# A state space stage rebuilt: shared banks, quadratics for the polynomial, two Silu blocks, and D times x on TensorE

**Trace summary.** The page is one execution under the profiler, slowest core; times in us unless marked ns, Lnnn a source line. Parts: engine busy times, 40 slices in busy tenths (PEclk is TensorE's granted clock), DMA queues, the critical chain, the costliest instruction groups (busy, mean ns, idle before and its releaser), DMA issues. The chain is left out here.

```text
span 3348.1 us, 49628 instructions
## 1 busy us (share of the span) xinstructions
PE 2475.0 (74%) x17670; PEld 1227.2 (37%) x17678; DVE 2246.2 (67%) x4538; ACT 1495.1 (45%) x2911; POOL 1146.9 (34%) x1172
## 2 busy tenths in 40 slices
PE   3999997784888885656467777767525937989986
PEld 1333333442444443546322222222214922333334
DVE  4888867884667663642388878888642247888844
ACT  1787771120455562323244543444311214777752
POOL 3222204442212101332345555555573433232001
PEclk9999997776799996768778776777757967999988
DMA  5121100001112111007500000000016932222000
GB/s 164 33 39 22 38 1 0 1 1 19 32 34 46 26 25 57 22 23 263 169 0 0 0 1 0 0 0 0 6 34 199 314 102 42 40 37 35 21 4 23
DMA packets 129159, 157.04 MB, mean 47 GB/s; under 512 B 18001, under 2 KB 110289, under 8 KB 128305
## 3 DMA queue, kind: packets, MB, share of 16 engines
q1 hardware_dynamic: 119248, 139.91, 16.0%
q0 software_dynamic: 6592, 13.56, 1.2%
q10 hardware_dynamic: 3072, 0.40, 0.1%
HBM read 95.56 MB, written 25.59 MB: 36 GB/s over the span
## 5 line engine op out<-in xcount | busy, mean ns | idle before, releaser
L422 DVE TENSOR_REDUCE a_mx<-banks 128x1 f32<-128x512 f32 (+3 forms) x1536 | 882.1, 617 | 256.5 <-PE banks L762 125.7
L633 ACT ACTIVATE a_prob<-banks 128x512 f32<-128x512 f32 (+3 forms) x1536 | 774.1, 545 | 381.2 <-PE banks L785 160.8
L785 PE MATMUL banks<-a_Qs,a_Ks 64*128 64x512 bf16 (+3 forms) x1536 | 511.9, 366 | 49.0 <-ACT a_prob L633 42.1
L762 PE MATMUL banks<-a_Ks,a_Qs 63*128 63x512 bf16 (+3 forms) x1536 | 503.4, 375 | 46.9 <-DVE a_mx L422 32.8
L813 PE MATMUL banks<-a_prob,a_vaug 128*32 128x256 f32 (+2 forms) x5632 | 444.4, 388 | 0.8 <-ACT a_prob L633 0.5
L2062 PE MATMUL banks<-m_hc,kc 128*128 128x512 f32 x512 | 341.5, 767 | 117.7 <-POOL m_hc L1938 98.8
L1938 POOL TENSOR_TENSOR m_hc<-m_h,m_cs 128x512 f32<-128x512 f32 x256 | 328.0, 1298 | 285.2 <-DVE m_h L1802 275.3
L1985 ACT ACTIVATE banks<-m_dt,acoef 128x512 f32<-128x512 f32 x256 | 175.8, 690 | 297.1 <-DVE m_h L1802 296.8
L1802 DVE TENSOR_TENSOR_SCAN m_h<-banks,m_u 128x512 f32<-128x512 f32 x256 | 301.4, 1208 | 0.0
L762 PEld LDWEIGHTS banks<-a_Ks,a_Qs 63*128 63x128 bf16 x1536 | 126.6, 95 | 408.2 <-DVE a_mx L422 213.4
L1787 DVE TENSOR_TENSOR m_u<-m_dtx,banks 128x1024 f32<-128x1024 f32 x128 | 155.2, 1213 | 105.2 <-PE banks L2043 102.6
(11 more groups left out here) (404 smaller groups left out, 4596.6 us busy)
## 6 DMA issues: line engine op xcount, KB each, us to landing
c_wbuf<-in_w2e SPq DMA_DIRECT2D x71, 512.0 KB
b_wbuf<-in_w1e SPq DMA_DIRECT2D x39, 578.0 KB
a_Ks<-a_parts SPq DMA_DIRECT2D x288, 64.0 KB
a_Qs<-a_parts SPq DMA_DIRECT2D x288, 64.0 KB
rows_in<-in_unused SPq DMA_DIRECT2D x1, 4579.5 KB, 16.8
c_yb<-rows_in SPq DMA_DIRECT2D x71, 64.5 KB
a_mixed_in<-rows_back SPq DMA_DIRECT2D x16, 256.0 KB, 4.0
a_Qs<-a_negm ACTq DMA_DIRECT2D x192, 2.0 KB
```

Source lines behind the costliest of these rows:

```text
L422: dve.tensor_reduce(mx[:, g % 2, col:col + 1], M[:, k % 3, 0:keys[j]], AX.X, ALU.max).then_inc(S("max_read"), 1)
L633: act.activation(prob[:, n % 8, first_query[kt]:T], Sc[:, n % 2, first_query[kt]:T], ACT.Exp, scale=scale).then_inc(S("exped"), 1)
L762: i = pe.matmul(M[:, k % 3, 0:keys[j]], Qs[lo:lo + LAST, b % 4, pair, j * P:(j + 1) * P], Ks[lo:lo + LAST, b % 4, pair, 0:keys[j]], start= ...
L785: i = pe.matmul(Sc[:, n % 2, q0:T], Ks[lo:lo + HALF, b % 4, pair, kt * P:(kt + 1) * P], Qs[lo:lo + HALF, b % 4, pair, q0:T], start=True, s ...
```

**Starting point.**

| | before |
|---|---|
| median of 3 runs | 3344.35 us (3341.31 to 3345.94) |
| the profiled execution's own time | 3349.86 us |
| its span | 3348.1 us |
| granted TensorE clock, mean | 0.833 |
| busy: PE, DVE, ACT, POOL | 2475.0, 2246.2, 1495.1, 1146.9 us |
| state space stage: first load issued, first scan, last scan | 1624.92, 1696.10, 2383.5 us |

**Task.**

```python
xz = x @ W_in
xc, z = jnp.split(xz, 2, axis=-1)
xp = jnp.pad(xc, ((0, 0), (D_CONV - 1, 0), (0, 0)))
xconv = conv_b
for k in range(D_CONV):
    xconv = xconv + xp[:, k:k + Ll, :] * conv_w[:, k]
xs = jax.nn.silu(xconv)
A = -jnp.exp(A_log)
x_dbl = xs @ W_x
d_raw = x_dbl[..., :1]
Bp = x_dbl[..., 1:1 + D_STATE]
Cp = x_dbl[..., 1 + D_STATE:]
delta = jax.nn.softplus(d_raw * w_dt + b_dt)

def step(h, inp):
    dt, b, c, xt = inp
    At = jnp.exp(dt[..., None] * A)
    h = At * h + (dt * xt)[..., None] * b[:, None, :]
    y = jnp.einsum('bdn,bn->bd', h, c)
    return (h, y)
...
y = jnp.swapaxes(ys, 0, 1) + xs * D
y = y * jax.nn.silu(z)
return y @ W_out
```

**Change tried.**

- The polynomial of degree nine is written as a product: exp(-|v|) times four quadratics, each a square by ACT (with a shift) plus a constant, multiplied up by DVE. The roots come from numpy when the program is built. exp(-|v|) now lies in SBUF, no longer in PSUM.
- B and C spreads share two banks in turn: B of step k in bank k % 2, C of step k in the other, and B of step k+1 there once ACT has copied C. B of a step is issued during the step before.
- The four Silu of a batch stand in two blocks of two.
- The "end" parts of all eight batches stand early in the stage (before: four of them there, four between the steps); their scaling is done by ACT.
- D times x is a matmul with a diagonal matrix that starts the sum over states; ACT then copies the sums out of PSUM (before: two DVE operations did both).
- The last subtraction for G moves from DVE to POOL. The places in the order (LEAD and the yields) are set anew.

The diff, cut to its core:

```diff
+ROOTS = [r for r in np.roots(LOG1P[::-1]) if r.imag > 0]
+LEADS = [LOG1P[-1]] + [1.0] * (len(ROOTS) - 1)
+QUADS = [(c ** 0.5, -(c ** 0.5) * r.real, c * r.imag ** 2) for c, r in zip(LEADS, ROOTS)]
...
-            STEP, LEAD = 4.0, 66.0
+            STEP, LEAD = 4.0, 70.0
+            POLY, SOFT = (53.5, 55.5, 56.8, 58.9), 60.2
...
+                skip = room("skip", [P, NCH, P])
+                sq, shift = room("sq", [P, NQ, NCH, T]), room("shift", [P, NQ])
...
-                Y, Bs, Cs, A, X = flat[:, 0:2, :], flat[:, 2, :], flat[:, 3, :], flat[:, 4:6, :], flat[:, 6:8, :]
+                Y, R, A, X = flat[:, 0:2, :], flat[:, 2:4, :], flat[:, 4:6, :], flat[:, 6:8, :]
...
-                        dve.tensor_tensor(u[:, k % 3], dtx[:, b % 2], Bs.unsqueeze(1).broadcast_to([P, NCH, T]),
+                        dve.tensor_tensor(u[:, k % 3], dtx[:, b % 2], R[:, k % 2, :].unsqueeze(1).broadcast_to([P, NCH, T]),
...
+                    for c in range(NCH):
+                        i = dve.tensor_scalar(skip[:, c, :], ident, wc("dcol")[:, c:c + 1], None, ALU.mult)
+                    i.then_inc(S("skips"), 1)
...
-                    return (1.0 + 7.0 * b, 6.0 + 10.5 * (b > 0) + 7.0 * b - 7.0 * (b > 0)) if b < 4 else (begin(b) - 14.0, begin(b) - 9.0)
+                    return 1.0 if b == 0 else begin(0) + 2.0 + 3.0 * (b - 1)
...
-                    yield late
-                    dve.wait_ge(S("end_rstd"), b + 1)
-                    for j in range(NT):
-                        i = dve.tensor_scalar(g[:, j, :], g[:, j, :], mom1[:, b % 2, j, 0:1], small1[:, b % 2, 1, j:j + 1],
-                                              ALU.subtract, ALU.mult)
-                    i.then_inc(S("end_scaled"), 1)
-                    if b < 4:
-                        dve.wait_ge(S("end_scaled"), b + 1)
-                        link(dve, dve.tensor_tensor(g, g, rep(wc("g2")), ALU.mult))
-                        dve.wait_ge(S("end_based"), b + 1)
-                        dve.tensor_tensor(xres[:, b], g, xres[:, b], ALU.add).then_inc(S("x_ready"), 1)
...
+                    yield end_at(b) + 5.5
+                    dve.wait_ge(S("end_scaled"), b + 1)
+                    link(dve, dve.tensor_tensor(g, g, rep(wc("g2")), ALU.mult))
+                    dve.wait_ge(S("end_based"), b + 1)
+                    dve.tensor_tensor(xres[:, b], g, xres[:, b], ALU.add).then_inc(S("x_ready"), 1)
...
+                def scalar_end(act, b):
+                    g, own = back_in[:, b], small1[:, b % 2]
+                    yield end_at(b) + 4.0
+                    act.wait_ge(S("end_shift"), b + 1)
+                    for j in range(NT):
+                        i = act.activation(g[:, j, :], g[:, j, :], ACT.Identity, bias=own[:, 3, j:j + 1], scale=own[:, 1, j:j + 1])
+                    i.then_inc(S("end_scaled"), 1)
...
-                    for n, factor in enumerate(LOG1P[::-1]):
-                        yield t + 40.0 + 1.3 * n
-                        if n == 0:
-                            dve.wait_ge(S("e_ready"), b + 1)
-                            if b:
-                                dve.wait_ge(S("soft"), b)
-                            i = dve.tensor_scalar(q[:, :, :], X[:, :, :], factor, None, ALU.mult)
-                        else:
-                            dve.wait_ge(S("poly"), (len(LOG1P) - 1) * b + n)
-                            i = dve.scalar_tensor_tensor(q[:, :, :], q[:, :, :], factor, X[:, :, :], ALU.add, ALU.mult)
-                        i.then_inc(S("poly" if n < len(LOG1P) - 1 else "powers"), 1)
-                    yield t + 52.0
+                    for n in range(NQ):
+                        yield t + POLY[n]
+                        dve.wait_ge(S("squared"), NQ * b + n + 1)
+                        if n == 0 and b:
+                            dve.wait_ge(S("soft"), b)
+                        if n:
+                            dve.wait_ge(S("poly"), (NQ - 1) * b + n)
+                        i = dve.scalar_tensor_tensor(q[:, :, :], sq[:, n], QUADS[n][2], q[:, :, :] if n else mag[:, :, :],
+                                                     ALU.add, ALU.mult)
+                        i.then_inc(S("poly" if n < NQ - 1 else "powers"), 1)
+                    yield t + SOFT
...
-                    yield t + 52.5
-                    dve.wait_ge(S("mid_part"), b + 1)
-                    dve.tensor_tensor(G[64:96, b % 2, :], rest[64:96, :], mid[64:96, :],
-                                      ALU.subtract).then_inc(S("parted"), 1)
                     end = at(DS * (b + 1))
-                    yield end + 5.0
-                    dve.wait_ge(S("summed"), NCH * DS * (b + 1))
-                    if b:
-                        dve.wait_ge(S("out_projected"), b)
-                    for c in range(NCH):
-                        i = dve.scalar_tensor_tensor(yf[:, c, :], xs[:, b % 2, c, :], wc("dcol")[:, c:c + 1], Y[:, c, :],
-                                                     ALU.mult, ALU.add)
-                    i.then_inc(S("y_read"), 1)
...
+                    yield t + 59.8
+                    gp.wait_ge(S("mid_part"), b + 1)
+                    if b:
+                        gp.wait_ge(S("weighed"), NCH * (DS * b - 3))
+                    else:
+                        gp.wait_ge(S("end_shift"), B)
+                    gp.tensor_tensor(G[64:96, b % 2, :], rest[64:96, :], mid[64:96, :],
+                                     ALU.subtract).then_inc(S("parted"), 1)
+                    yield t + 60.1
+                    gp.wait_ge(S("parted"), b + 1)
...
-                    yield t + 30.5
-                    if b >= 2:
-                        act.wait_ge(S("gated"), b - 1)
                     for n in range(4):
+                        if n % 2 == 0:
+                            yield t + (29.2, 37.2)[n // 2]
+                        if n == 2 and b >= 2:
+                            act.wait_ge(S("gated"), b - 1)
                         act.wait_ge(S("in_projected"), 4 * b + n + 1)
                         target, c = (xs, n) if n < 2 else (zs, n - 2)
+                        if n < 2 and b >= 2:
+                            act.wait_ge(S("y_read"), b - 1)
                         bias = wc("convb")[:, c:c + 1] if n < 2 else 0.0
-                        act.activation(target[:, b % 2, c, :], X[:, 1 - c, :], ACT.Silu, bias=bias).then_inc(S("silu"), 1)
-                    yield t + 34.5
+                        act.activation(target[:, b % 2, c, :], X[:, c, :], ACT.Silu, bias=bias).then_inc(S("silu"), 1)
+                    yield t + 45.2
+                    act.wait_ge(S("bc_projected"), b + 1)
...
+                    act.activation(mag[:, :, :], mag[:, :, :], ACT.Exp, scale=-1.0).then_inc(S("e_ready"), 1)
+                    for n in range(NQ):
+                        if n in (1, 3):
+                            yield t + (53.2 if n == 1 else 57.2)
+                        if n == 0:
+                            act.wait_ge(S("e_ready"), b + 1)
+                            act.wait_ge(S("shifts"), 1)
+                        act.activation(sq[:, n], mag[:, :, :], ACT.Square, bias=shift[:, n:n + 1],
+                                       scale=QUADS[n][0]).then_inc(S("squared"), 1)
...
+                def scalar_sums(act):
+                    for b in range(B):
+                        yield at(DS * (b + 1)) + 5.2
+                        act.wait_ge(S("summed"), NCH * DS * (b + 1))
+                        if b:
+                            act.wait_ge(S("out_projected"), b)
+                        for c in range(NCH):
+                            i = act.activation(yf[:, c, :], Y[:, c, :], ACT.Copy)
+                        i.then_inc(S("y_read"), 1)
...
+                    def spread_b(k):
                         b, n = divmod(k, DS)
                         if n == 0:
                             pe.wait_ge(S("parted"), b + 1)
                         if k:
+                            pe.wait_ge(S("c_taken"), k)
+                        pe.matmul(R[:, k % 2, :], kb("sel32", 96)[:, n:n + 1].broadcast_to([96, P]), G[:, b % 2, :],
+                                  start=True, stop=True).then_inc(S("b_spread"), 1)
...
+                        yield at(k) - 5.6
+                        if k:
                             pe.wait_ge(S("u_ready"), k)
-                        pe.matmul(Bs, kb("sel32", 96)[:, n:n + 1].broadcast_to([96, P]), G[:, b % 2, :], start=True,
-                                  stop=True).then_inc(S("b_spread"), 1)
-                        if k:
-                            pe.wait_ge(S("c_taken"), k)
-                        pe.matmul(Cs, kb("sel32", 96)[:, DS + n:DS + n + 1].broadcast_to([96, P]), G[:, b % 2, :],
-                                  start=True, stop=True).then_inc(S("c_spread"), 1)
-
-                    for k in range(DS * B):
-                        yield at(k) - 3.4
-                        spread(k)
```

(154 more changed lines are left out.)

29 lines of the change are left out of this document (16 added, 13 removed).

**Forecast.** The prediction took the vector engine to set the pace of the state space stage. From 3344 us it took 120 for the batches and 8 for the fill, giving 3216, shaded to 3222 for TensorE; range 3185 to 3268 us.

**Effect.** Run time went down by 4.0%.

The changed kernel takes 3208.66 us (median of 4 runs, 3207.52 to 3216.57) against 3345.14 us before (4 runs); the ratio is 0.9597, 95% interval 0.9577 to 0.9616: 136 us faster. The forecast was 3222 us.

A forecast was written before the change was run, and what follows sets the result against it.

The forecast's parts named there:

- the G subtraction: State space stage: moving it from the vector engine to GpSimd takes 1.5 us a batch off the vector engine.
- VectorE sets the pace, and a batch loses 9 us of its work: State space stage: polynomial 6.0 us, subtraction for G 1.5 and two yf operations 1.4 leave the pacing vector engine per batch.
- Half of its idle time, 7 us a batch, comes back: State space stage: earlier B spread and split Silu block recover 7 of the vector engine's 14.6 us idle a batch.
- 7.5 batches at 16 us, 120 us: State space steps: each batch loses about 16 us of work and idle time, 120 us over 7.5 batches.
- The fill gets 8 us shorter: Fill: batch 0's statistics wait only behind its own end, and the serial polynomial is shorter; 8 us counted despite crowded ends.
- TensorE's clock costs 6 us of the sum: Whole sum: two more matmuls a batch on TensorE, which slows when its clock falls; 3216 shaded to 3222 us.
- ScalarE's copies of C gate the spread and stall the scan, to 3355 us: Steps: ScalarE blocks stall the scan through the B spread, 10 us more waiting a batch, longer fill; slower given 0.03.
- D times x on TensorE: State space stage: the two yf operations leave the vector engine for ScalarE and TensorE, 1.4 us a batch.

**Why the prediction was right, and where it was not.**

**The main cause.** The kernel got 136 us faster (3345 to 3209) because each batch of the state space stage went from 87.5 us (95.7 where it held an end part) to 71.7. What makes that possible is that the spread of B over the partitions (a matmul of 0.4 us on TensorE, for which VectorE's product u = dt x B waits) is issued a step ahead. With the spreads of B and C and the copy of C put back to their old banks and places, and all other parts of the change kept, the kernel took 3341.8 us, the old time, although VectorE had hardly more work (63.4 us a batch) than in the full change (62.4): it idled 27 us of 90.6, 25.6 of them before the u products. TensorE works in order, and the spread stood behind projections that wait for a Silu of ScalarE; VectorE once waited 8.00 us for it. With separate banks again, but B issued half a step earlier than at the old place and C and its copy early too, the kernel took 3228.7 us: the places in the orders give 113 of the 130 us that the late ones cost, the shared banks and the still earlier place of B that they allow 17.

**It does not do it alone.** The early spread put by itself into the kernel before gave 30 us (3315.0). There the u products stopped waiting, but waits came up elsewhere, in a batch that held an end part 12.5 us: 4.2 for the decays behind the long Silu block, 3.5 for the output projection, 2.5 for G, 2.3 for the sums. The changed kernel with one Silu block took 3240.8 us (26 us by the ratios), and with the polynomial of degree nine 3279.9 us (75 us, of which some 23 by the trace are VectorE and GpSimd slowing each other, brought in by the run's edit). The costs of undoing single parts, 130 + 75 + 26 us, come to far more than the 136 us gained: the parts are links of one chain, not terms of a sum. In particular, with the late spread all the rest together brought 4 us by the ratios, which the interval allows to be none (0.9987, 0.9972 to 1.0001), and the waits for B were longer than in the kernel before (25.6 against 14.3 us a batch). The places in the orders were set for the whole change; how much of the 130 us an order fitted to the late spread would win back stays open. So do the worth of the G subtraction on GpSimd and of the other new places, which no run took back.

Point by point:

- *VectorE sets the pace, and a batch loses 9 us of its work.* Right for the whole change: its busy time in a plain batch fell by 10.4 us, and it is still the busiest engine, 62.4 of 71.7 us. One item was counted too small: the G subtraction, put at 1.5 us from the mean of five, takes 2.80 in the batch that was read. As a term of its own the 9 us do not hold: with the late spread VectorE had 9.4 us less work a batch than in the kernel before, and the batch took 90.6 us, not less than 87.5.
- *Half of its idle time, 7 us a batch, comes back.* Close: 5.4 us (14.6 to 9.3), and the reason given, the B spread a step earlier, is the one that the runs bear out. The loss per plain batch was forecast at 16 us and measured at 15.8. Of the waits left, two kinds were named, two behind the Silu blocks (1.77 and 1.26 us) and two for the squares (1.38 and 1.19); the longest, 2.28 us for the output projection, was not. That the two parts add up to 15.8 where 16 was forecast is partly luck: more work went and less idle time.
- *7.5 batches at 16 us, 120 us.* Mis-sized: the steps lost 134 us (688.6 to 554.8). The estimate took one plain batch for all. The four that held an end part were 92.7 to 95.9 us long and lost 21 to 24 us each; the first and the last lost 9 and 3. Of the 8.2 us by which one with an end part was longer than a plain one, 4.0 were VectorE's work and 4.2 waiting; put back between the steps of the changed kernel (with its scaling on ScalarE), an end part costs 3.75 us.
- *The fill gets 8 us shorter.* This step failed: 71.2 us before, 71.9 after. Batch 0's own norm does come 12.6 us earlier in the stage, and from the first Silu to the first scan it takes 26.6 us instead of 32.5, but ScalarE now scales the end parts of all eight batches ahead of the first Silu, and TensorE, done with the convolution, waits 11.42 us for that Silu, which starts 45.3 us into the stage instead of 38.7. That eight end parts crowd the stretch was foreseen, its size was not. With four end parts put back between the steps the fill took 60.1 us; the steps then grew by 15 us, and the kernel took 3211.9 us.
- *TensorE's clock costs 6 us of the sum.* The wrong direction: with two more matmuls a batch TensorE was busy 57.6 us instead of 65.6, and the granted clock of a batch rose from 0.81 to 0.90 of 2.4 GHz. In the kernel before it fell to 0.50, the lower of the two levels (1.2 GHz), during the stretch of polynomial operations on VectorE, in which TensorE had little to do (busy 2.6, 1.8 and 2.1 us in the three stretches of 4 us from 1824 to 1836), and stayed there from 1836 to 1856 us, in the changed kernel only from 1816 to 1824. The end of that stretch in the kernel before (window, length, then PE, PEld, DVE, ACT and POOL busy, then the granted clock):

```profile
1840.00:1851.30 11.30, 7.26 (x8) 1.64 (x8) 11.21 (x9) 3.14 (x6) 6.96 (x5) 0.50 0.00 0
```

  What the faster clock is worth in the kernel's time no run shows.
- *ScalarE's copies of C gate the spread and stall the scan, to 3355 us.* This did not come about: a batch has 1.3 us of waits for the spread. The Silu blocks do hold the scans up, by 3.0 us a batch.
- D times x on TensorE was counted within the 9 us at 1.4 us a batch. Put back on VectorE it changed the batch by 0.2 us and the kernel to 3214.5 us, no clear difference: that work falls into a wait.

The total came out 13 us above the measured time, and that it did not come out further off is luck in part. The gain in the steps was put 14 us too low, and 6 us were taken off for a clock that in fact rose: both made the forecast too slow. The fill was credited with 8 us that it did not give, which offset nearly half of that.

**What to carry to other kernels.**

- When an engine takes work in order, look at what stands in front of the short instruction that the pacing engine waits for. Here a matmul of 0.4 us, issued half a step earlier together with its neighbour and the copy behind it, was worth 113 us, and 9 us less work a batch on the pacing engine was worth nothing measurable as long as that matmul stayed where it was.
- Undo the parts of a joint change one by one before crediting any: of the five taken back here, two (D times x on TensorE, half of the end parts in the fill) were worth nothing measurable, and the costs of undoing the others overlap.
- Setup work moved into a fill is not free where it stands ahead of the fill's own chain: four end parts fewer ahead of the first Silu made the fill 11.8 us shorter. Placing them behind that Silu is the order to try next; it was not run.

**What the runs showed of the hardware.**

- VectorE and GpSimd slow each other down when both of VectorE's operands lie in SBUF: two operations of 128x1024 that took 2.45 us with one operand in PSUM took 3.40 us with both in SBUF while GpSimd multiplied two SBUF tiles, whose two multiplications took 4.41 us instead of 2.50. The Trainium skill, "SBUF — State Buffer", section "Who interferes with whom", says that "A DVE instruction with two SBUF inputs contends with a GpSimd instruction that reads SBUF"; the trace agrees. In the changed kernel the quadratics, too, have both operands in SBUF, but all 28 of them in the steps took 1.20 to 1.23 us. Where two of them ran beside GpSimd, the first had started just before it, and GpSimd paid, 4.42 us for its two multiplications:

```profile
1809.23 1.20 DVE L1915 SCALAR_TENSOR_TENSOR m_q<-m_sq,m_q 128x1024 f32<-128x1024 f32 x1
1809.39 4.42 POOL L1941 TENSOR_TENSOR m_hc<-m_h,m_cs 128x512 f32<-128x512 f32 x2 [3.48 <-DVE m_h L1811]
```

- One operation of the polynomial, tensor times constant on 128x1024, took 0.69 us from SBUF, in the changed kernel with the polynomial of degree nine put back, and 1.20 us from PSUM, in the kernel before.
- A change of ScalarE's table cost its 1.28 us and no more. The last copy ahead of it ended at 1781.80, the load began at 1781.82, and the Silu at 1783.11:

```profile
1781.20 0.60 ACT L1987 ACTIVATE m_cs<-banks 128x512 f32<-128x512 f32 x1 [0.60 <-PE banks L2085]
...
1781.82 1.28 ACT L2023 ACT_TABLE_LOAD   x1
...
1783.11 1.27 ACT L2023 ACTIVATE m_xs<-banks,w_c 128x512 f32<-128x512 f32 x2
```

The Trainium skill, "ScalarE: Activation LUTs", section "What ACT_TABLE_LOAD costs", gives 1283 ns for the load, with which the trace agrees, and another 1380 ns of drain, which this trace does not show; the measurement decides.

- The code ahead of the stage is the same in all kernels, yet the stage's first instruction came between 1610.3 and 1628.4 us in the profiles of the changed kernel and its variants, and at 1624.9 us in that of the kernel before. Of the 142 us between the two profiled spans, 11.6 are of this kind, and they are no part of the gain.
